# Start-up of an attention kernel: queues written out to the eighth tile, the third batch's load and batch 1's statistics moved up

**Profile.** One profiled execution on the slowest core, in us unless ns is written; L12 is line 12 of the kernel. 1 busy time (PEld: TensorE's weight loads), 2 busy tenths in 40 slices (PEclk: granted clock), 3 DMA queues, 4 the chain that ended last, 5 costly groups with the idle time before them and its releaser, 6 DMA issues.

```text
span 1690.4 us, 23398 instructions
## 1 busy us (share of the span) xinstructions
PE 1679.6 (99%) x8578; PEld 839.2 (50%) x8578; DVE 1284.0 (76%) x2797; ACT 864.5 (51%) x1251; POOL 258.2 (15%) x164
## 2 busy tenths in 40 slices
PE   9899999999999999999999999999999999999999
PEld 5455454544454545454544545454545454545454
DVE  8877777777777777777778777777777777777764
ACT  7455544555544555455555455554555554555442
POOL 0211110111101111011111011110111110111100
PEclk9999999999999999999999999999999999999999
DMA  4555555555556555565556555565654655555454
GB/s 128 109 112 131 107 125 137 109 129 106 131 125 130 115 128 109 128 131 111 129 106 137 125 132 113 105 132 127 134 106 107 133 128 133 114 120 116 101 109 116
DMA packets 559362, 203.94 MB, mean 121 GB/s; under 512 B 541969, under 2 KB 542225, under 8 KB 559250
## 3 DMA queue, kind: packets, MB, share of 16 engines
q1 hardware_dynamic: 559104, 202.45, 55.2%
q10 hardware_dynamic: 146, 0.01, 0.0%
HBM read 34.61 MB, written 33.55 MB: 40 GB/s over the span
## 4 chain that ended last, share of the span: by engine, by line
PE 97%; DVE 2%; ACT 0%; issue 0%; POOL 0%; DVEq 0%
PE ps_s L820 39%; PE ps_x L820 19%; PE ps_o L889 13%; PE ps_o L890 13%; PE ps_o L891 13%; DVE negmax L552 0%; ACT prob L402 0%; DVE p_lo L581 0%; DVE norm L655 0%; DVE t_lo L535 0%; PE ps_x L904 0%; DVE shift L565 0%; POOL rstd L326 0%; DVE norm L529 0%; PE ps_x L803 0%
## 5 line engine op out<-in xcount | busy, mean ns | idle before, releaser
L410 ACT ACTIVATE p_hi<-prob,inverse 128x1024 f16<-128x1024 f32 x256 | 294.0, 1148 | 390.0 <-DVE inverse L576 390.0
L402 ACT ACTIVATE prob<-ps_s,shift,unscale 128x1024 f32<-128x1024 f32 x256 | 308.1, 1203 | 257.2 <-DVE shift L565 257.2
L552 DVE TENSOR_REDUCE negmax<-ps_s 128x1 f32<-128x1024 f32 x256 | 312.2, 1220 | 112.7 <-PE ps_s L820 112.6
L820 PE MATMUL ps_s<-n_hi,t_hi 128*128 128x512 f16 x1024 | 388.4, 379 | 1.6 <-DVE t_lo L535 1.3
L820 PE MATMUL ps_s<-n_hi,t_lo 128*128 128x512 f16 x1024 | 388.1, 379 | 0.0
L820 PE MATMUL ps_s<-n_lo,t_hi 128*128 128x512 f16 x1024 | 388.1, 379 | 0.0
L889 PE MATMUL ps_o<-pt_hi,v_hi 128*128 128x512 f16 (+1 forms) x1024 | 387.2, 378 | 0.4 <-DMA pt_lo<-p_lo 0.4
L890 PE MATMUL ps_o<-pt_lo,v_hi 128*128 128x512 f16 (+1 forms) x1024 | 387.2, 378 | 0.0
L891 PE MATMUL ps_o<-pt_hi,v_lo 128*128 128x512 f16 (+1 forms) x1024 | 387.2, 378 | 0.0
L581 DVE SCALAR_TENSOR_TENSOR p_lo<-prob,inverse,p_hi 128x1024 f16<-128x1024 f32 x256 | 329.5, 1287 | 1.4 <-ACT p_hi L410 1.4
L331 POOL TENSOR_TENSOR n_lo<-norm,n_hi 128x1024 f16<-128x1024 f32 x62 | 132.0, 2130 | 315.2 <-ACT n_hi L364 315.2
(11 more groups left out here) (131 smaller groups left out, 1709.3 us busy)
## 6 DMA issues: line engine op xcount, KB each, us to landing
ximg<-in_x SPq DMA_DIRECT2D x31, 1024.0 KB, 5.3
out<-ximg SPq DMA_DIRECT2D x31, 1024.0 KB, 4.7
pt_hi<-p_hi SPq DMA_TRANSPOSE x256, 3.0
pt_lo<-p_lo SPq DMA_TRANSPOSE x256, 3.1
ximg<-in_x SPq DMA_DIRECT2D x2, 512.0 KB, 5.4
out<-ximg SPq DMA_DIRECT2D x3, 256.0 KB, 2.0
wqk<-in_qkv_w SPq DMA_DIRECT2D x1, 512.0 KB, 4.2
wv<-in_qkv_w SPq DMA_DIRECT2D x1, 256.0 KB, 6.0
```

Of the source, the lines that this page charges most:

```text
L402: nc.scalar.activation(prob[:, j, :], ps_s[g % 2][:, :], ACT.Exp, bias=shift[:, j:j + 1], scale=unscale[:, 0:1], accum_out=rowsum[:, j:j + ...
L410: nc.scalar.activation(p_hi[:, j, :], prob[:, j, :], ACT.Copy, scale=inverse[:, j:j + 1]).then_inc(phi_ready, 1)
L552: V.tensor_reduce(negmax[:, g % GT:g % GT + 1], ps_s[g % 2][:, :], AX.X, ALU.max, negate=True).then_inc(max_ready, 1)
L820: last = T.matmul(dst, lhs(k), rhs(k), start=(n == 1), stop=(n == 3 * chunks))
```

**Old kernel.**

- time, median of 3 runs: 1693.84 us (1692.78 to 1694.36)
- time of the profiled execution: 1692.33 us, span 1690.4 us
- TensorE busy: 1679.6 us (99%)
- VectorE busy: 1284.0 us (76%)
- ScalarE busy: 864.5 us (51%)
- `p_lo` on VectorE, 256 times: 1287 ns each in the mean
- group statistics of batch 1 on VectorE: begin at 48.13 us
- `rstd` of batch 1 on GpSimd: from 49.57 us, 1.66 us
- normalisation of batch 1 on VectorE: from 51.27 us, 1.53 us
- GpSimd busy: 258.2 us (15%)
- granted TensorE clock: 1.00

**Reference program.**

```
x: (32, 256, 32, 32) f32; 8 groups, eps 1e-5
h = group_norm(x) * w + b
q, k, v = split(einsum('bchw,oc->bohw', h, qkv_w) + qkv_b)     # N = 1024 tokens, C = 256
attn = softmax(einsum('bqc,bck->bqk', q, k) * C**-0.5)         # 1024 x 1024 for each image
h = proj_w @ (attn @ v) + proj_b
out = x + h
```

**Change tried.** The loops of ScalarE and VectorE now start at tile 8 (QT) in place of tile 6 (FILL), and the tiles before are written out in another order. In VectorE's queue the group statistics of batch 1 come ahead of the maximum of tile 5, the normalisation ahead of the inverse of tile 4, and the second `t` pieces of batch 0 are pulled apart and ahead of `p_lo` of tile 1. TensorE makes the first of these `t` pieces before the scores of tile 3. On SyncE the load of batch 2 is issued right behind that of batch 1 and no longer after the first transposes. On GpSimd the `rstd` of batch 1 comes ahead of the bias addition of batch 0, which no longer waits for `p_lo` of tile 3.

```diff
--- before.py
+++ after.py
@@ -295,14 +295,14 @@
             sp.dma_start(wv[:, :, :].rearrange("p t c -> p (t c)"), qkv_v[:, 2, :]).then_inc(wv_loaded, 16)
             sp.dma_start(wpt[:, :, :].rearrange("p t c -> p (t c)"),
                          proj_w_t.rearrange("(p t) c -> p (t c)", t=CK)).then_inc(projw_loaded, 16)
-            for b in range(1, XRING - 2):
+            for b in range(1, XRING - 1):
                 load(b)
 
             for g in range(END):
                 b, i = divmod(g, QT)
                 if 1 <= g <= SLOTS:
                     transpose(g - 1)
-                if i == LOAD_AT and b + XRING - 2 < B:
+                if i == LOAD_AT and b > 0 and b + XRING - 2 < B:
                     load(b + XRING - 2)
                 if g in STORES:
                     b = STORES[g]
@@ -335,7 +335,6 @@
                 if b == 0:
                     pool.wait_ge(bout_ready, 1)
                     pool.wait_ge(nlo0[2], 1)
-                    pool.wait_ge(plo_ready, GT)
                 else:
                     pool.wait_ge(n32_ready, b * CK)
                 for c in range(CK):
@@ -348,10 +347,11 @@
                             channel_multiplier=1).then_inc(ident_ready, 1)
             pool.wait_ge(consts, 1)
             inverse_deviation(0)
-
+            inverse_deviation(1)
             add_bias(0)
             for b in range(1, B):
-                inverse_deviation(b)
+                if b > 1:
+                    inverse_deviation(b)
                 for h in range(2):
                     split_low(b, h)
                 add_bias(b)
@@ -453,25 +453,32 @@
             probability_high(0)
             exponent(2)
             v_high(0, 1)
+            t_high(0, 0, 1)
             probability_high(1)
+            t_high(0, 1, 1)
             exponent(3)
-            for m in range(CK):
-                t_high(0, m, 1)
             for k in range(2, GT):
                 probability_high(k)
                 v_high(0, k)
             v_high(0, GT)
             exponent(GT)
             v_high(0, GT + 1)
-            probability_high(GT)
             exponent(GT + 1)
             v_high(0, FILL)
-            for h in range(2):
-                split_high(1, h)
-
-            for g in range(FILL, SLOTS + 1):
+            probability_high(GT)
+            split_high(1, 0)
+            v_high(0, FILL + 1)
+            split_high(1, 1)
+            probability_high(GT + 1)
+            exponent(FILL)
+            for m in range(CK):
+                t_high(1, m, 0)
+            exponent(FILL + 1)
+            probability_high(FILL)
+
+            for g in range(QT, SLOTS + 1):
                 b, i = divmod(g, QT)
-                if FILL < g < SLOTS:
+                if g < SLOTS:
                     v_high(b, i)
                 probability_high(g - 1)
                 if g < SLOTS:
@@ -734,39 +741,58 @@
             logit_shift(2)
             v_low(0, 0)
             probability_low(0)
-            invert(1)
-            scale_inverse(1)
+            for g in range(1, 3):
+                invert(g)
+                scale_inverse(g)
+            v_low(0, 1)
+            t_low(0, 0, 1)
             maximum(3)
             top_logit(3)
             logit_shift(3)
-            invert(2)
-            scale_inverse(2)
-            v_low(0, 1)
+            t_low(0, 1, 1)
             probability_low(1)
-            for m in range(CK):
-                t_low(0, m, 1)
             invert(3)
             scale_inverse(3)
-            for k in range(2, GT):
-                probability_low(k)
-                v_low(0, k)
+            probability_low(2)
+            v_low(0, 2)
+            maximum(GT)
             query_term(0, GT)
-            maximum(GT)
             top_logit(GT)
             logit_shift(GT)
+            v_low(0, 3)
             v_low(0, GT)
+            probability_low(3)
+            group_stats(1)
+            maximum(GT + 1)
             query_term(0, GT + 1)
-            maximum(GT + 1)
             top_logit(GT + 1)
             logit_shift(GT + 1)
+            normalise(1)
             invert(GT)
             scale_inverse(GT)
-            v_low(0, GT + 1)
-            group_stats(1)
+            for k in range(GT + 1, FILL):
+                v_low(0, k)
+            query_term(0, FILL)
+            v_low(0, FILL)
             probability_low(GT)
-            normalise(1)
-
-            for g in range(FILL, END):
+            invert(GT + 1)
+            scale_inverse(GT + 1)
+            maximum(FILL)
+            top_logit(FILL)
+            logit_shift(FILL)
+            query_term(0, FILL + 1)
+            v_low(0, FILL + 1)
+            probability_low(GT + 1)
+            maximum(FILL + 1)
+            top_logit(FILL + 1)
+            logit_shift(FILL + 1)
+            for m in range(CK):
+                t_low(1, m, 0)
+            invert(FILL)
+            scale_inverse(FILL)
+            probability_low(FILL)
+
+            for g in range(QT, END):
                 b, i = divmod(g, QT)
                 if g < SLOTS:
                     query_term(b, i)
@@ -973,9 +999,9 @@
             scores(2)
             for k in range(2):
                 v_piece(0, k)
+            t_piece(0, 0, 1)
             scores(3)
-            for m in range(CK):
-                t_piece(0, m, 1)
+            t_piece(0, 1, 1)
             for k in range(2, GT):
                 v_piece(0, k)
             for g in range(GT, FILL):
```

**Estimate beforehand.** TensorE was taken to bound the kernel, with 6.02 us of start-up waits as ceiling. Idle left of 1.9 us, or 3.2 us with the collision, meant gaining 4.1 or 2.8 us; taking 3.5 gave 1690.3 us, range 1687.9 to 1692.6.

**Effect.** About level: a run takes 0.27% less time than it did.

The changed kernel takes 1688.63 us (median of 9 runs, 1688.20 to 1689.14); the kernel before, measured again beside it, takes 1693.66 us (9 runs, 1692.28 to 1694.44). The ratio is 0.9973 with a 95% interval from 0.9963 to 0.9983: the change is faster by 0.27%, or 5.0 us in the medians.

A forecast was written before the change was run, and what follows sets the result against it.

The forecast's parts named there:

- this cause and its mechanism: Batch 1's waits on TensorE: statistics 3.5 us earlier and v_lo of tile 7 ahead of p_lo leave 0.5 of 4.27 us.
- TensorE bounds the kernel: Whole span: TensorE busy 99%, with no idle time from 70 us to 1660 us, so only earlier waits can be regained.
- The term for the early waits: Batch 0's t_lo: ready 1.1 us earlier, but most of the 1.34 us wait returns as a new one of 0.9 us.
- The step on the collision: add_bias(0) on GpSimd, now after rstd, can run beside normalise and delay VectorE by up to 1.3 us.
- the whole sum without the collision: TensorE's start-up idle left if add_bias does not delay VectorE: 0.2 + 0.9 + 0.3 + 0.5 = 1.9 us.
- The way to no change: Start-up: collision as long as before, early wait back in full, under 3 us regained, 1692.0 us; chance 0.42 within 0.2%.
- the load is nearly free: Third batch's load off the transposes' queues: their 0.41 us wait stays about as it is, as the last p_lo ends later.
- the sum of waits as a ceiling: TensorE's five start-up waits, 6.02 us in all, are the most the change can give back; no matmul added or removed.

**Why the time came out below the forecast, and which steps held.**

The forecast was 1690.3 us, a gain of 3.5 us out of at most 6.02 us. The measured time was 1688.63 us, a gain of 5.0 us in the medians and 4.1 us in the profiled spans. So 0.6 us of the difference are waits that went beyond the forecast, and about 0.9 us come from the two levels of time that the kernel before has.

**The main cause is the place of batch 1's normalisation and of one `v_lo` in VectorE's queue.** Both decide how long TensorE waits for its first two t pieces of batch 1. Before the change it waited 1.60 + 2.15 + 0.52 = 4.27 us there, after it 0.49 + 0.49 = 0.98 us. With the group statistics and the normalisation alone put back late, the kernel took 1691.46 us against 1688.63 us, and the first of these waits was 3.01 us. With the `v_lo` of tile 7 alone put back behind the `p_lo` of tile 5, it took 1690.80 us, and the second wait was 2.14 us, as before the change. Of the 2.8 us of the first of these, about 1.6 us are the waits (the four of its ten runs with a mean granted clock of 1.000 took 1690.24 to 1690.66 us), and the rest is a fall of the clock behind the 3.01 us wait. The two parts overlap, as either of them alone leaves TensorE waiting in the same stretch, so their 2.8 and 2.2 us are not to be added. The forecast named this cause and its mechanism rightly.

**That TensorE bounds the kernel, with no idle time from 70 us on, held.** The span fell by 4.1 us and TensorE's waits by 6.02 - 1.95 = 4.07 us.

**The term for the early waits was too large: the 1.34 us wait was to come back as 0.2 + 0.9 us, and it came back as 0.33 + 0.25 us.** I expected the scores ahead of the second wait to end near 39.8 us and the `v_lo` of tile 2 to end near 40.6 us, behind a `p_lo`; they ended at 40.02 and 40.22 us. The larger part of the miss is the `v_lo`. The `p_lo` ahead of it starts at 38.60 us and is listed with 1.28 us, but the next instruction starts at 39.80 us, 1.20 us later. ScalarE's instructions, too, start about 0.1 us before the listed end of the one ahead. I had strung listed durations together, and over five or six instructions that gave several tenths of a microsecond too much. With this part alone undone the kernel took 1689.28 us, so the t pieces are worth about 0.65 us and not the 0.24 us of the forecast.

**The step on the collision was right in its mechanism, and its price of 1.3 us was too high.** GpSimd's bias addition, now behind `rstd`, does run beside the normalisation on VectorE: its two instructions took 2.26 us and not 1.53 us, 0.73 us more. Part of this may have reached TensorE. The `v_lo` of tile 5 behind it held up nothing, as TensorE was busy with the values of the first half until 50.6 us. But the inverse of tile 4 stands behind the normalisation, too: ScalarE was idle for 0.86 us until it came, made `p_hi` of tile 4 from 49.91 us and then the first `n_hi` from 50.96 us, which released `n_lo` on GpSimd at 52.09 us, and for `n_lo` TensorE waited 0.49 us. So the collision lies on the way to this wait and can have cost at most its 0.49 us; no run took the collision away, and how much of it is the collision's is not shown. The waits left for batch 1 are 0.98 us in all, where the sum had 0.5 us without the collision and 1.8 us with it. That the whole sum without the collision came to 1.9 us of idle time, against 1.95 us measured, is luck: it has two errors of opposite sign, 0.5 us too much early and 0.5 us too little late. The way to no change that the forecast named, the full return of the early wait and a `p_lo` as long as before, did not come: 0.58 of 1.34 us returned, and the `p_lo` took 2.71 us and not 3.23 us.

The Trainium skill (GPSIMD Engine Reference, Specifications) lists GpSimd's interfaces to the on-chip memory as shared with VectorE, with contention for VectorE's two-port modes and for two inputs from that memory. The traces agree: `p_lo`, which has two such inputs, went from 1.28 us to between 2.14 and 3.23 us beside GpSimd, while the maximum, which reads its only tensor from PSUM, stayed at 1.21 us.

**That the load is nearly free held.** With it put back the changed kernel took 1688.68 us. Moved alone in the kernel before, it gave 1694.13 us, ratio 1.0005 (0.9996 to 1.0014).

**The step that failed is the sum of waits as a ceiling, taken off a median that holds something else.** The sum came from one profiled execution, of 1692.33 us, whose granted clock was 1.00 throughout, while the forecast started from a median of 1693.84 us. In 50 further runs the kernel before fell into two groups, 24 runs from 1692.14 to 1692.67 us and 26 from 1693.57 to 1694.88 us, with none between, and the changed kernel showed only one, 1688.20 to 1689.14 us. The median before is thus one of two levels some 1.6 us apart. Against the lower one the gain is 3.7 us (median 1692.35 us), against the upper one 5.4 us (median 1693.99 us), and the measured 5.0 us compare mostly with the upper one.

The levels go with TensorE's clock. Two profiles of slightly edited versions of the kernel before, of 1693.90 and 1693.94 us, show what an upper run can hold: behind a wait of about 2.2 us the granted clock falls to 0.50 until 64 us, seven or more matmuls take 0.63 us and not 0.38 us, and the span from the first scores on is 0.9 us longer. The mean granted clock of each run ties this to the groups: in the kernel before it is 0.999 or 0.998 in all 26 upper runs, and 1.000 in 22 of the 24 lower ones (0.999 in two). The changed kernel has no wait above 0.49 us in this stretch, and its mean clock is 1.000 in all nine runs; so it is in 17 runs of two versions of it with the load or the t pieces put back, whose longest waits are 0.53 and 1.35 us. So a long wait could cost more than its own length, and that part of the gain, about 0.9 us, was not in the sum. What stays open is why the clock falls in some runs of one kernel and not in others: no run of the unchanged kernel before was profiled in the upper group, and filling its 1.60 us wait with six unused matmuls left both groups in place (1693.80 us), as the 2.22 us wait behind it was enough for the fall.

**What to carry to other kernels.**

Where one engine bounds the kernel, list its waits in the start-up one by one, and ask of each what stands ahead of the releasing instruction in its own queue; moving one line (`v_lo` ahead of a `p_lo`) took away 2.1 us of wait here. When walking a queue forward, use start-to-start distances from the timeline and not listed durations, and before you charge a collision with another engine, follow what stands behind it, over every queue, to the wait of the bounding engine that it can lengthen: here the way led over ScalarE, and the cost was at most the 0.49 us of that wait. Before calling the sum of waits a ceiling, look at whether the times of the kernel form more than one group, and at the mean granted clock of each run: a profile shows one of the groups only.

**What was unexpected of the hardware.**

The granted clock of TensorE fell to 0.50 (1.2 GHz) after waits of 2.18, 2.22 and 3.01 us in an otherwise busy stretch, and stayed there for 3 to 7 us. It did not fall after a wait of 2.14 us in one profile, nor after 1.60 and 2.15 us with 1.3 us of matmuls between them in another. The same kernel does both: with the 3.01 us wait the mean clock was lowered in six of ten runs, with the 2.14 us wait in two of ten, and in the kernel before in 28 of 50. So the length of the wait alone does not decide it. The Trainium skill (TensorE: Matmul & The Clock Gate, What's actually happening) describes a monitor of activity that runs freely and is not reset when a kernel starts. That would fit a fall in one execution and none in another of the same kernel; no run here shows the monitor.

The eight fp32 matmuls of `ps_s<-wks,wqk` near 7.7 us took 1.90 us in the profiles of before and after, but 2.62 to 3.28 us in the profiles of the six edited kernels, none of whose edits touches them. This moved the first scores by 0.6 to 1.3 us. The clock in the records is 1.00 in that stretch in all eight profiles, so the cause stays open. It is why spans are compared here from the first scores on; whole spans of single executions of these kernels should not be compared to better than about a microsecond.
